# One-hot slot table and transferred shift rows in an attention and expert-routing kernel

## The edit

The slot table is built on chip. For each of the 64 groups of 128 choices, VectorE compares a choice's position with 0 to 127 (a one-hot of places), and TensorE multiplies it with the one-hot of experts, scaled by token number within the tile and by tile number; the sums are the token of each slot. All 32 probabilities of a token are stored behind its row, so the gather of 288 elements brings the weights with it. The three shift rows of the next unit are made by one transpose at the sixth step (instead of eight at the last), a copy of 24 partitions, and three transfers into the query stack; the auxiliary tasks go from six to five per unit. The value products are taken in batches of seven tiles and one instead of six and two; the first batch and the second half of the last shared piece change places across the boundary of the phases. The loads of the stacks no longer wait for the expert's down projection.

```diff
-VALUE_BATCH = (range(0, 6), range(6, 8))
+VALUE_BATCH = (range(0, 7), range(7, 8))
...
-            pool.wait_ge(dest_ready, 1)
-            pool.wait_ge(table_cleared, 16)
-            for t in range(NT):
-                for kk in range(TOPK):
-                    pool.indirect_dma_start(
-                        out=slot_table, out_offset=bass.IndirectOffsetOnAxis(ap=DI[:, kk, t:t + 1], axis=0),
-                        in_=RWS[:, t, kk, :], in_offset=None, bounds_check=CAP * E - 1, oob_is_err=False)\
-                        .then_inc(scattered, 16)
-            pool.wait_ge(scattered, 16 * NT * TOPK)
-            pool.dma_start(TABS[:, :], slot_table.rearrange("(c e) w -> c (e w)", e=E)).then_inc(table_loaded, 16)
             chain(0, 0)
...
+            def place(g):                       # VectorE
+                if g >= 2:
+                    dve.wait_ge(place_free, g - 1)
+                for n in range(16 * g, 16 * g + 16):
+                    t, kk = n // TOPK, n % TOPK
+                    ins = dve.tensor_scalar(PLACE[:, g % 2, n % 16, :], IOC[:, :], PK[:, t, kk:kk + 1], None, ALU.is_equal)
+                ins.then_inc(place_ready, 1)
...
+            def place_choices(g):               # TensorE
+                o = bank(POS0)[:, 0:2 * E].rearrange("p (w e) -> p w e", w=2)
+                pe.wait_ge(place_ready, g + 1)
+                for n in range(16 * g, 16 * g + 16):
+                    t, kk = n // TOPK, n % TOPK
+                    ins = pe.matmul(o, PLACE[:, g % 2, n % 16, :], IDS[:, t, kk, :, :],
+                                    start=(n == 0), stop=(n == NT * TOPK - 1))
+                ins.then_inc(place_free, 1)
...
                     if i >= 1:                  # VectorE, task i of the query and key split
                         third_part(i - 1)
+                    if i in (2, 4):
+                        place(1 + i // 2)
+                    if i == 8:
+                        finish_table()
...
-            def c_transpose(o, ready, parts_count):
-                pe.wait_ge(c_parts_ready, parts_count)
-                for i in range(NQ):
-                    ins = pe.transpose(o[SHIFT:SHIFT + 3, i * P // 2:(i + 1) * P // 2].bitcast(BF16),
-                                       C3[:, i, :], IDB[:, :])
-                ins.then_inc(ready, 1)
+            def c_transpose(it, k):
+                pe.wait_ge(c_parts_ready, unit(it, k, 1, 1))
+                if k >= 2:
+                    pe.wait_ge(c_turned, unit(it, k))
+                    pe.wait_ge(o_evacuated, unit(it, k, 1, -1))
+                pe.transpose(PSB[0:3 * NQ, O_BANK, C_COL:C_COL + P // 2].bitcast(BF16),
+                             C3[:, :, :].rearrange("p a t -> p (a t)"), IDB[:, :]).then_inc(c_flipped, 1)
...
-                dve.tensor_copy(QS[k % SLOTS][SHIFT:SHIFT + 3, :], PSB[SHIFT:SHIFT + 3, AUX + b, :].bitcast(BF16))\
-                    .then_inc(c_rows_ready, 1)
+                dve.tensor_copy(CT[:, :], PSB[0:3 * NQ, O_BANK, C_COL:C_COL + P // 2].bitcast(BF16))\
+                    .then_inc(c_turned, 1)
...
+            def store_shift(it, k):             # SyncE
+                hold(sp, c_turned, unit(it, k, 1, 1))
+                rows = QS[k % SLOTS]
+                for a in range(3):
+                    sp.dma_start(rows[SHIFT + a:SHIFT + a + 1, :].rearrange("o (t q) -> o t q", q=P),
+                                 CT[NQ * a:NQ * a + NQ, :]).then_inc(c_rows_ready, 16)
...
             def phase(it, k):                   # SyncE
-                hold(sp, p2_ready, unit(it, k, NQ))
-                bank_, before = aux(it, k - 1, DN)
-                hold(sp, aux_ready[bank_], before + 1)
-                load_stack(unit(it, k, DH, 3 * DH), unit(it, k, 1, 3), (k + 3) % SLOTS)
-                load_expert(unit(it, k, 1, 3), (k + 3) % SLOTS)
-                store_heads(it, k - 1)
+                if k >= 1 and exists(it, k + 3):
+                    hold(sp, p2_ready, unit(it, k, NQ))
+                    load_stack(unit(it, k, DH, 3 * DH), unit(it, k, 1, 3), (k + 3) % SLOTS)
+                if exists(it, k - 1) and exists(it, k + 3):
+                    bank_, before = aux(it, k - 1, DN)
+                    hold(sp, aux_ready[bank_], before + 1)
+                    load_expert(unit(it, k, 1, 3), (k + 3) % SLOTS)
+                if exists(it, k - 1):
+                    store_heads(it, k - 1)
+                if exists(it, k + 1):
+                    store_shift(it, k + 1)
...
             def phase(it, k):                   # TensorE, after
                 for s in range(NQ):
                     if exists(it, k + 2):
                         pass1(it, k + 2, s)
                     if exists(it, k):
                         pass2(it, k, s, exists(it, k + 2))
                     if s == 0 and exists(it, k - 1):
                         values(it, k - 1, 0)
                     if s == 1 and exists(it, k - 1):
                         expert_down(it, k - 1, *aux_begin(it, k - 1, DN))
                     if s == 1 and exists(it, k):
                         expert_transpose(it, k, *aux_begin(it, k, TR))
                     if s == 2 and exists(it, k - 1):
                         values(it, k - 1, 1)
                     if s in (2, 3) and exists(it, k):
                         shared(it, k, SA, s - 2)
                     if s in (4, 5) and exists(it, k):
                         expert_up(it, k, s - 4)
                     if s == 5 and exists(it, k + 1):
                         c_transpose(it, k + 1)
                     if s in (6, 7) and exists(it, k):
                         shared(it, k, SB, s - 6)
```

More of the change, by code:

```diff
@@ L53 @@
 O_BANK, AUX = 5, 6
-TR, SA, GU, SB, C, DN = range(6)
-AUX_TASKS = 6
+TR, SA, GU, SB, DN = range(5)
+AUX_TASKS = 5
+C_COL = 256
 W0, XN0, R0, XF0, QK0, POS0, QK1, V0, U0 = 0, 4, 12, 14, 22, 26, 31, 39, 47
@@ L149, in build @@
         WU = [sb(f"WU{r}", [P, KC, F]) for r in range(SLOTS)]
-        WD = [sb(f"WD{r}", [FE, 2, D]) for r in range(SLOTS)]
+        WDS = sb("WDS", [P, SLOTS, 2, D])
+        WD = [WDS[0:FE, r] for r in range(SLOTS)]
+        PLACE = WDS[:, :, :, :].rearrange("p r a d -> p (r a d)").bitcast(BF16)\
+            .rearrange("p (h n c) -> p h n c", h=2, c=CAP)
         SWGH = sb("SWGH", [P, KC, FS], F32R)
@@ L300, in build @@
         c_parts_ready = sem("c_parts_ready")
+        c_flipped = sem("c_flipped")
+        c_turned = sem("c_turned")
         c_rows_ready = sem("c_rows_ready")
@@ L391, in aux_done, with phases, exists @@
             return silu_done, silu(it, k, task) + 1
-        def phases(eng, phase):
-            phase(0, 0, True, True)
-            phase(0, 1, False, True)
+        def phases(eng, phase, peel=2):
+            for k in range(peel):
+                phase(0, k)
             with eng.Fori(0, UNITS // SLOTS - 1) as it:
[L398 to L401, removed]
+                for k in range(peel, peel + SLOTS):
+                    phase(it, k)
+            for k in range(peel + UNITS - SLOTS, UNITS + 1):
+                phase(0, k)
+        def exists(it, k):
+            return not isinstance(it, int) or 0 <= k < UNITS
         def is_last(it, k):
@@ L527, in phase @@
             def phase(it, k):
-                hold(sp, p2_ready, unit(it, k, NQ))
-                bank_, before = aux(it, k - 1, DN)
-                hold(sp, aux_ready[bank_], before + 1)
-                load_stack(unit(it, k, DH, 3 * DH), unit(it, k, 1, 3), (k + 3) % SLOTS)
-                load_expert(unit(it, k, 1, 3), (k + 3) % SLOTS)
-                store_heads(it, k - 1)
+                if k >= 1 and exists(it, k + 3):
[9 more added lines that the diff above has]
+                    store_shift(it, k + 1)
+                if isinstance(it, int) and k == UNITS - 2:
+                    sp.wait_ge(p2_ready, (UNITS - 2) * NQ)
+                    for r in range(SLOTS):
+                        sp.wait_ge(o_stored[r], 64 * (H // SLOTS + 1))
+                    load_attended(0)
+                if isinstance(it, int) and k == UNITS:
+                    sp.wait_ge(p2_ready, UNITS * NQ)
+                    for r in range(SLOTS):
+                        sp.wait_ge(o_stored[r], 64 * (UNITS // SLOTS + 1))
+                    load_attended(1)
+            def store_shift(it, k):
[4 more added lines that the diff above has]
+                                 CT[NQ * a:NQ * a + NQ, :]).then_inc(c_rows_ready, 16)
             def store_heads(it, k):
@@ L542, in store_heads @@
                         .then_inc(o_stored[k % SLOTS], 16)
[L545 to L549, removed]
             def load_attended(b):
@@ L553, in load_attended @@
                 sp.dma_start(ATTS[:, :, b, :], rows).then_inc(att_loaded[b], 16)
-            store_heads(UNITS // SLOTS - 1, 0)
-            store_heads(UNITS // SLOTS - 1, 1)
             for r in range(SLOTS):
[L559 to L568, removed]
+                sp.sem_inc(o_stored[r], 64)
```

(177 more changed lines are left out.)

221 lines of the change are left out of this document (92 added, 129 removed).

## The program it belongs to

```python
xn = layernorm(x)
# attention: scores = q k^T * scale + rel * slope, causal
attn = maximum(softmax(scores), 1e-10)
s = (attn @ v) @ out_w.T + out_b
# experts: xf = w_norm * rmsnorm(xn)
probs = softmax(xf @ w_router); w_topk, sel = top_k(probs, 4)
# the choices of each expert in token order; those from position 128 on are dropped
y[e] = (silu(buf[e] @ w_gate[e]) * (buf[e] @ w_up[e])) @ w_down[e]
out[token] += w_topk * y[expert, position]
out += sigmoid(xf @ w_shared_gate) * shared_ffn(xf)
result = x + s * silu(xn + out)
```

## Baseline

| | |
|---|---|
| time, median of 3 (us) | 709.91 (708.89 to 711.64) |
| profiled execution: time, span (us) | 710.24, 708.6 |
| TensorE busy (us) | 584.1 (82%) |
| VectorE busy (us) | 475.6 (67%) |
| ScalarE busy (us) | 455.0 (64%) |
| GpSimd busy (us) | 343.2 (48%) |
| granted clock, mean | 0.926 |
| GpSimd busy, tenths, slices of 17.7 us | 8800777765444444454454345445544434454114 |
| TensorE busy, tenths | 2499966308999999999999899899999999989990 |

### Its profile

One profiled execution on the slowest core, in us unless ns is written; L12 is line 12 of the kernel. 1 busy time (PEld: TensorE's weight loads), 2 busy tenths in 40 slices (PEclk: granted clock), 3 DMA queues, 4 the chain that ended last, 5 costly groups with the idle time before them and its releaser, 6 DMA issues.

```text
span 708.6 us, 18108 instructions
## 1 busy us (share of the span) xinstructions
PE 584.1 (82%) x5050; PEld 425.7 (60%) x5050; DVE 475.6 (67%) x964; ACT 455.0 (64%) x1050; POOL 343.2 (48%) x704
## 2 busy tenths in 40 slices
PE   2499966308999999999999899899999999989990
PEld 1393544105666666676676676677666666767670
DVE  6968636306776777777668867777877787675324
ACT  2212852307777887788777778877877778786421
POOL 8800777765444444454454345445544434454114
PEclk9659995556999999999999999999999999999996
DMA  8980565700233433343434334333533433331358
GB/s 259 148 262 0 181 155 144 228 4 15 70 84 76 93 81 83 78 98 91 106 76 90 75 75 98 82 82 77 114 96 78 87 77 82 78 79 24 87 179 129
DMA packets 77266, 71.24 MB, mean 101 GB/s; under 512 B 16579, under 2 KB 67589, under 8 KB 77205
## 3 DMA queue, kind: packets, MB, share of 16 engines
q1 hardware_dynamic: 64932, 58.41, 31.2%
q0 software_dynamic: 12304, 12.48, 10.9%
HBM read 47.88 MB, written 25.10 MB: 103 GB/s over the span
## 4 chain that ended last, share of the span: by engine, by line
PE 53%; issue 12%; DVE 12%; POOL 10%; ACT 7%; DMA 4%; POOLq 1%; SPq 0%; DVEq 0%; ACTq 0%
POOL slot_table L1442 9%; PE PSB L725 7%; PE PSB L825 7%; PE PSB L743 6%; PE PSB L699 5%; PE PSB L817 5%; PE PSB L789 5%; PE PSB L799 5%; PE PSB L746 5%; ACT PB L980 4%; PE PSB L721 3%; DVE NEGM L1221 3%; ACT PSB L971 2%; PE PSB L616 2%; PE PSB L695 2%
## 5 line engine op out<-in xcount | busy, mean ns | idle before, releaser
L1221 DVE TENSOR_REDUCE NEGM<-PSB 128x1 f32<-128x1024 f32 (+7 forms) x256 | 192.0, 752 | 63.1 <-PE PSB L699 62.2
L980 ACT ACTIVATE PB<-PSB 128x128 f32<-128x128 f32 (+7 forms) x256 | 165.9, 649 | 39.4 <-PE PSB L725 34.9
L971 ACT ACTIVATE PSB<-PSB,NEGM 128x1024 f32<-128x1024 f32 (+7 forms) x256 | 182.8, 714 | 11.1 <-DVE NEGM L1221 9.2
L1227 DVE TENSOR_SCALAR PB<-PB 128x128 f32<-128x128 f32 (+7 forms) x256 | 115.7, 460 | 58.4 <-ACT PB L980 54.7
L699 PE MATMUL PSB<-STACKS 111*128 111x512 bf16 (+3 forms) x384 | 110.1, 343 | 0.0
L725 PE MATMUL PSB<-STACKS 111*128 111x512 bf16 (+3 forms) x384 | 104.9, 327 | 0.0
L1442 POOL DMA_INDIRECT slot_table<-XE,DI x64 | 65.6, 1025 | 54.4 <-DVE DI L1199 35.2
L695 PE MATMUL PSB<-MQ,IDB 128*128 128x128 bf16 x256 | 58.8, 230 | 33.5 <-ACT PSB L971 32.9
L721 PE MATMUL PSB<-MK,IDB 128*128 128x128 bf16 x256 | 57.8, 227 | 22.1 <-ACT PSB L971 13.5
L1508 POOL DMA_INDIRECT moe_rows<-YE,IDX x32 | 53.7, 1678 | 45.6 <-issue 45.6
L743 PE MATMUL PSB<-PB,VH 128*32 128x256 f32 x640 | 67.3, 383 | 0.0
(11 more groups left out here) (191 smaller groups left out, 1286.9 us busy)
## 6 DMA issues: line engine op xcount, KB each, us to landing
STACKS<-q_parts SPq DMA_DIRECT2D x192, 32.0 KB
STACKS<-k_parts SPq DMA_DIRECT2D x192, 32.0 KB
WG<-in_L_ffn_w_gate_dram SPq DMA_DIRECT2D x32, 176.0 KB
WU<-in_L_ffn_w_up_dram SPq DMA_DIRECT2D x32, 176.0 KB
WD<-in_L_ffn_w_down_dram SPq DMA_DIRECT2D x32, 176.0 KB
q_parts<-PB SPq DMA_DIRECT2D x8, 384.0 KB, 2.7
k_parts<-PB SPq DMA_DIRECT2D x8, 384.0 KB, 3.0
XN<-in_L_attn_qkv_dram SPq DMA_DIRECT2D x4, 512.0 KB, 5.7
```

Source lines behind the costliest of these rows:

```text
L971: act.activation(sc, sc, ACT.Exp, bias=NEGM[:, par, i:i + 1], accum_out=LSUM[:, par, i:i + 1]).then_inc(exp1_done, 1)
L980: act.activation(PB[:, k % 2, prob_offset(s):prob_offset(s) + (s + 1) * P], psf[:, base:base + (s + 1) * P], ACT.Exp).then_inc(exp2_done, 1)
L1221: dve.tensor_reduce(NEGM[:, par, i:i + 1], psf[:, base:base + (i + 1) * P], AX_X, ALU.max, negate=True).then_inc(max_ready, 1)
L1227: dve.tensor_scalar(p, p, FLOOR, 0.0, ALU.subtract, ALU.max).then_inc(clamp_done, 1)
```

## Expected

It took GpSimd's scatters ahead of unit 0's correction chain to bound the start-up and TensorE the loop. Start-up, loop and end summed as 710 - 18 - 18 - 1 = 673 us, range 652 to 694.

## On the chip

New time over old: 0.9369, so faster.

| | before | after |
|---|---|---|
| time, median (us) | 710.29 (10 runs, 707.87 to 712.28) | 665.27 (9 runs, 663.07 to 668.73) |
| profiled execution: time, span (us) | 710.24, 708.6 | 669.5, 667.9 |
| TensorE busy in the span (us) | 584.1 | 575.1 |
| VectorE busy (us) | 475.6 | 463.9 |
| ScalarE busy (us) | 455.0 | 455.5 |

The ratio is 0.9369, with a 95% interval of 0.9346 to 0.9391: 45 us less.

What follows compares the result with a forecast made beforehand.

Steps and rivals of the forecast that it cites:

- The start-up's size: Start-up, before the loop: idle time goes nearly whole, less 4 us and 3 us of charges; net about -18 us.
- the idle 24.65 us: Start-up: ScalarE's wait for the first result of unit 0's correction chain; expected to go nearly whole.
- Both charges: Start-up: 4 us for 64 small matmuls and some 70 VectorE operations; 3 us for the first shift landing by transfers.
- The start-up's reason: Start-up: unit 0's correction chain stands behind 64 scatters (65.6 us) in GpSimd's queue; ScalarE, TensorE and others wait for it.
- The loop's size: Loop: 0.6 us granted per unit, 18 us over 30 units.
- The mechanism: Loop: TensorE is the limit, about 16 us per unit; the change removes most of its named waits and transposes.
- The 0.63 us wait for an exponential at the fifth step: Loop, TensorE at the fifth step: 0.63 us per unit, among the items the change was to mostly remove.
- The 0.53 us wait ahead of the down projection: Loop, TensorE: 0.53 us per unit waiting for the shared gate, among the items the change was to mostly remove.
- The strongest way to be slower: Loop: shift transfers queue behind 14 stack and three expert loads, stalling second passes 2 us; about 733 us; slower 0.05.
- the 1.4 us reckoned from another store: Loop, new shift path: three issues after the sixth step's transpose, near 0.48 us each by the store of heads.
- the 4 us forecast: Loop, new shift path: three issues and a 2.7 us landing, about 4 us, just fitting before the next second pass.
- The drained end: End of the kernel: stays, perhaps 1 us better.

## Review

### Why the prediction was right, and where its reasons were not

**Outcome.** The forecast was 673 us, with 652 to 694 as the range; measured were 665.27 us. In the traces about half of the gain comes from the start-up (20.3 us) and a little over half from the loop (22.1 us). The main cause in the start-up is that GpSimd's queue no longer holds the 64 scatters: with 64 scatters put back ahead of unit 0's correction chain the changed kernel took 688.8 us (23.5 more). In the loop it is less work and less waiting on TensorE: with its order at the phase boundary and the value batches of before it took 676.88 us (11.6 more), with eight shift transposes per unit 679.21 us (13.9 more). Each was put back alone; the three losses add up to 49 us for a gain of 45, so little is left for anything else.

**The start-up's size was right.** Forecast: the idle 24.65 us go, less 4 us for the new table work and 3 us for the first shift by transfers, net 18. In the traces unit 0's expert transpose moved from 166.8 to 146.4 us, 20.3 us. The first pass-1 matmul came 2.5 us later (117.81 to 120.30 us), and from the shift's transpose to the first pass 2 went 4.4 us instead of 1.9, 2.3 us of it waiting for the transferred rows. Both charges were close, each slightly too high.

**The start-up's reason was half of the truth.** The prediction read the wait from the row of ScalarE: it waited for unit 0's correction chain, which stood behind the scatters in GpSimd's queue, so that chain was named as what holds the start. In the kernel before with the chain alone moved ahead of the last 16 scatters, ScalarE's wait vanished and the time did not: 711.7 us beside 709.7. TensorE then waited 25.05 us for the first gather of expert rows, which needs the finished slot table. Two waits covered the same time; only a change that ends both gains, and the one-hot table does: it is finished at 87.7 us, and GpSimd is idle when the chain's inputs come. The forecast's size came out because the scatters, which it rightly took away, stood behind both waits; it did not know of the second. A row that names what ended a wait names the last that came there, not the only one that would have.

The table's new work ran where it was expected to, and cost about what is said above: VectorE's 64 place comparisons took 10.7 us, TensorE waited 6.49 us for the positions' bank, and ScalarE's query and key tasks ended at 110.4 us instead of 106.2. Their last one waited 4.09 us for a store; which of these made the first pass 1 come later was not tried. The Trainium skill, page "DMA: Bandwidth & Descriptors", section "SWDGE vs HWDGE vs iDMA", says that for transfers issued from GpSimd software on its cores computes the descriptors, while those of SyncE are made in hardware. The trace agrees in that such a transfer takes GpSimd's own time: one scatter of 128 records of 16 bytes held it 0.97 us, with 0.30 us before the next. What it does in that time the trace does not show.

**The loop's size was a little low, and near in part by luck.** Granted were 0.6 us per unit; measured over 20 undisturbed units are 0.77 (16.02 to 15.25 us). The mechanism was right: TensorE is the limit, and its matmuls count. With the transpose issued eight times the period grows by 0.39 us, the whole length of the seven added matmuls; with the order and the batches of before it grows by 0.38 us; the two together make the 0.77. Of the forecast's single terms, two did not do what it said. The 0.63 us wait for an exponential at the fifth step, listed among what would mostly vanish, stayed at 0.64 us: nothing in the change touches what it waits for. The 0.53 us wait ahead of the down projection (which the trace before shows in three units of four) is gone, but not by moving the shared half: with the old order put back and the single transpose kept it did not return, and the period still grew by 0.38 us. That kernel gained 0.39 us per unit over the kernel before, as much as seven transposes cost by themselves, so the end of that wait and the smaller copy (0.21 instead of 0.70 us) seem to have bought little there. Which waits the order ends, and how much of its 0.38 us is the value batches', stays open.

**The strongest way to be slower came in small.** The forecast's danger was the shift's transfers queuing behind 14 stack loads and stalling each second pass by 2 us, about 733 us in all (its own terms give 734). The three issues took 2.06 us, longer than the 1.4 us reckoned from another store, but they come after the loads of that phase, and the next pass 2 begins 3.8 us after the transpose, near the 4 us forecast. That leaves no reserve: in every fourth unit the weight load ahead of pass 2 waits 0.49 us for the rows, and twice between units 1 and 31 TensorE's matmuls stood still for about 2 us (1.83 us at 220.77 us, when one issue took 1.62 us; 2.19 us in unit 31, the last), besides 2.27 us in front of unit 0 and 0.50 us in front of unit 30. So the stall is about as long as feared, but it comes at a few places instead of in each unit.

**The drained end did not gain.** The forecast had granted 1 us; in the traces the time after unit 30's transpose went from 61.8 to 63.5 us. All of the 1.7 us lies between the transposes of units 30 and 31 (13.37 to 15.11 us), where TensorE now waits 2.19 us for the shift rows, and 1.65 instead of 0.70 us for the gathered expert rows; after that both kernels take 48.4 us. The three kernels with one part put back took 60.8 to 62.8 us for the same end, so that the end as a whole is slower is not shown.

### What to carry to other kernels

Before crediting a wait's whole length to the instruction that ended it, ask what the waiting engine's queue meets next: if that depends on the same late resource, moving the first releaser alone gains nothing, and both have to be freed. Where TensorE is busy 94% of a loop, as here (423.5 of the 450 us from 170 us on), count its matmuls: seven redundant transposes of a few hundredths of a microsecond each cost 0.39 of 15.25 us per unit. A short path through DMA (a copy, three issues, a landing) costs nothing while ordinary work covers it, and the trace shows how near it is to being seen: look at the weight load ahead of the matmul that needs the data, and not only at the matmul. Read a loop's period over stretches without single long waits; here the mean over all 30 units gave 0.33 us for the seven transposes, and the undisturbed units gave 0.39.

### What the runs showed of the hardware

From about 111 us on, each scatter on GpSimd took 0.97 us with 0.30 us of pause to the next, alike in the kernel before and in the one with scatters put back; earlier, while queries and keys were stored, single ones took up to 1.44 us and 3.35 us. All 64 took 84.8 us (70.6 to 155.4 us) and 87.5 us (67.0 to 154.5 us). A transfer of 2 KB from 8 partitions into one row mostly took 0.63 us to issue, 0.69 us from one to the next, against 0.33 and 0.48 us for a store of heads; that was not expected. VectorE's sum over 2048 elements took 2.29 us in bf16 (L1186 after) as in f32 (L1194 before): the narrower type brought that operation nothing, while a product with a scalar over 2048 bf16 elements took 0.74 us (L1179).
